# Feature-major x tiles made by transposing DMAs, and two banks each for keys and values, in an eight-core linear-attention and feed-forward kernel

### Which function is being tuned?

```python
xn = layernorm(x)                              # x: (4, 4096, 2048) f32
q, k, v = xn @ Wq.T + bq, xn @ Wk.T + bk, xn @ Wv.T + bv   # 16 query heads, 4 key/value heads of 128
sq, sk = elu(q) + 1, elu(k) + 1                # keys and values repeated 4 times over the heads
kv    = einsum('bhsd,bhse->bhde', sk, v)       # summed over the whole sequence
norm  = einsum('bhsd,bhd->bhs', sq, sk.sum(axis=2))
attn  = einsum('bhsd,bhde->bhse', sq, kv) / (norm[..., None] + 1e-6)
s     = attn @ Wo.T
hid   = relu(xn @ sign(up).T * up_scale)       # 8192 hidden
g     = silu(hid @ sign(down).T * down_scale * output_scale)
y     = x + s * g
```

### What does the change do?

The 512 TensorE transposes, their identity and DVE's 32 copies are gone. In their place SP's queue issues one transposing DMA per tile, from SBUF to SBUF, as soon as ACT has normalized the tile; it is issued between the loads of x, one of which now follows each transpose. The two bank pairs that the transposes had used become a second bank each for keys and values, so TensorE may be one tile further ahead of DVE. Two of the seven jobs of the key/value stage move, one to the query stage and one to the output projection, and steps in the later stages shift a little with them. The query stage now waits for the last key and value sums, since its banks lie where those were.

```diff
-JOBS_AT_TILE = [3, 6, 10, 13, 17, 20, 24]
-JOBS_AT_QUERY = [1, 4, 7, 10, 13, 16, 19, 25]
-JOBS_AT_OUT = [2, 7, 12, 17, 22, 27, 37]
+JOBS_AT_TILE = [5, 9, 14, 18, 23]
+JOBS_AT_QUERY = [1, 4, 6, 9, 11, 14, 16, 21, 26]
+JOBS_AT_OUT = [2, 7, 11, 16, 20, 25, 34, 43]
...
-            def transposes(st):
-                e.wait_ge(xn_s, st + 1)
...
-                for dc in range(DC):
-                    mm = e.transpose(ps_tr[st % 2][:, dc * 128:(dc + 1) * 128],
-                                     xn_tm[st % 4][:, dc * 128:(dc + 1) * 128], ident[:])
-                mm.then_inc(tr_s, 1)
...
             for st in range(NSUB):
-                if 1 <= st < NSUB - 1:
-                    transposes(st + 1)
                 xd = xn_dst(st)
-                e.wait_ge(fm_s, st + 1)
-                if st >= 1:
-                    e.wait_ge(kb_s, st)
+                e.wait_ge(tr_in[st % 4], 16 * (st // 4 + 1))
+                if st >= 2:
+                    e.wait_ge(kb_s, st - 1)
...
-                    mm = e.matmul(ps_k[:, :], xd[:, dc, :], wkb[:, dc * KD:(dc + 1) * KD],
+                    mm = e.matmul(ps_k[st % 2][:, :], xd[:, dc, :],
+                                  wkb[:, dc * KD:(dc + 1) * KD],
...
-            def to_features(st):
-                e.wait_ge(tr_s, st + 1)
-                if st >= NOWN + 4:
-                    e.wait_ge(vps_s, st - 3)
-                e.tensor_copy(xn_dst(st), ps_tr[st % 2][:, :].rearrange(
-                    "p (d t) -> p d t", d=DC)).then_inc(fm_s, 1)
...
                 if st >= 4:
-                    e.wait_ge(tr_s, st - 3)
+                    e.wait_ge(tr_in[sl], 16 * (st // 4))
                 e.activation(xn_tm[sl], x_t[sl], AF.Identity,
...
+            def transpose(st):
+                e.wait_ge(xn_s, st + 1)
+                if st >= NOWN + 4:
+                    e.wait_ge(vps_s, st - 3)
+                e.dma_start_transpose(out=xn_dst(st), in_=xn_tm[st % 4]).then_inc(
+                    tr_in[st % 4], 16)
...
             x_load(0)
+            transpose(0)
             e.wait_ge(wk_in[1], 16)
             x_load(1)
             e.wait_ge(wk_in[3], 16)
             x_load(2)
+            transpose(1)
             e.wait_ge(wv_in[1], 16)
             x_load(3)
+            transpose(2)
             e.wait_ge(wv_in[3], 16)
-            for st in range(NSUB):
-                if st + 4 < NSUB:
-                    x_load(st + 4)
+            x_load(4)
+            transpose(3)
+            x_load(5)
+            x_load(6)
+            for st in range(4, NSUB):
+                transpose(st)
+                if st + 3 < NSUB:
+                    x_load(st + 3)
```

More of the change, by code:

```diff
@@ L136, in sb @@
             return top.enter_context(nc.sbuf_tensor(name, shape, dt))
-        ident = sb("ident", [128, 128], BF16)
         kvb = sb("kvb", [128, KD], BF16)
@@ L258, in build @@
         with ExitStack() as pa:
[L259 to L262, removed]
+            ps_k = [pa.enter_context(nc.psum_tensor(f"ps_k{i}", [128, 512], F32))
+                    for i in range(2)]
+            ps_v = [pa.enter_context(nc.psum_tensor(f"ps_v{i}", [128, 512], F32))
+                    for i in range(2)]
             ps_kv = pa.enter_context(nc.psum_tensor("ps_kv", [128, KD], F32))
@@ L284, in build @@
         smalls_in = sem("smalls_in")
-        ident_s = sem("ident_s")
         ones_s = sem("ones_s")
@@ L296, in build @@
         xn_s = sem("xn_s")
-        tr_s = sem("tr_s")
-        fm_s = sem("fm_s")
+        tr_in = [sem(f"tr_in{i}") for i in range(4)]
         kps_s = sem("kps_s")
@@ L398, in kv_sum @@
                 mm.then_inc(kv_s, 1)
-            transposes(0)
             for st in range(NSUB):
-                if 1 <= st < NSUB - 1:
-                    transposes(st + 1)
                 xd = xn_dst(st)
-                e.wait_ge(fm_s, st + 1)
-                if st >= 1:
-                    e.wait_ge(kb_s, st)
+                e.wait_ge(tr_in[st % 4], 16 * (st // 4 + 1))
+                if st >= 2:
+                    e.wait_ge(kb_s, st - 1)
                 for dc in range(DC):
@@ L410, in tensor_program @@
                         e.wait_ge(wk_in[dc // 4], 16)
-                    mm = e.matmul(ps_k[:, :], xd[:, dc, :], wkb[:, dc * KD:(dc + 1) * KD],
+                    mm = e.matmul(ps_k[st % 2][:, :], xd[:, dc, :],
+                                  wkb[:, dc * KD:(dc + 1) * KD],
                                   start=(dc == 0), stop=(dc == DC - 1))
                 mm.then_inc(kps_s, 1)
[L414 to L417, removed]
+                if st >= 2:
+                    e.wait_ge(vt_s, st - 1)
                 for dc in range(DC):
@@ L420, in tensor_program @@
                         e.wait_ge(wv_in[dc // 4], 16)
-                    mm = e.matmul(ps_v[:, :], xd[:, dc, :], wvb[:, dc * KD:(dc + 1) * KD],
+                    mm = e.matmul(ps_v[st % 2][:, :], xd[:, dc, :],
+                                  wvb[:, dc * KD:(dc + 1) * KD],
                                   start=(dc == 0), stop=(dc == DC - 1))
@@ L433, in query_unit @@
                 elif a == 0:
-                    e.wait_ge(fm_s, NSUB)
+                    e.wait_ge(kb_s, NSUB)
+                else:
+                    e.wait_ge(vt_s, NSUB)
                 for dc in range(DC):
@@ L676, in vector_program @@
             ln_shift(0)
-            to_features(0)
             for st in range(1, 3):
@@ L682, in vector_program @@
                 p = st % 2
-                if st + 1 < NSUB:
-                    to_features(st + 1)
                 if st + 3 < NSUB:
@@ L691, in vector_program @@
                     e.wait_ge(sk_s, st - 1)
-                e.tensor_tensor(kb[p], ps_k[:, :], bk_bc, ALU.add).then_inc(kb_s, 1)
+                e.tensor_tensor(kb[p], ps_k[p][:, :], bk_bc, ALU.add).then_inc(kb_s, 1)
                 e.wait_ge(kb_s, st + 1)
@@ L705, in vector_program @@
                 e.wait_ge(vps_s, st + 1)
-                e.tensor_tensor(v_t[p], ps_v[:, :], bv_bc, ALU.add).then_inc(vt_s, 1)
+                e.tensor_tensor(v_t[p], ps_v[p][:, :], bv_bc, ALU.add).then_inc(vt_s, 1)
                 if st - 5 in JOBS_AT_TILE:
@@ L1190, in scalar_program @@
                         job_sign(JWO + JOBS_AT_OUT.index(m - 4 - half), half)
-                if 56 <= m < 60:
-                    sign(0, m - 56)
+                if 59 <= m < 63:
+                    sign(0, m - 59)
             for c in range(NCH):
@@ L1281, in gpsimd_program @@
                 e.dma_start(wkb[:, cols], wk_cm[:, cols]).then_inc(wk_in[i], 16)
[L1282 to L1286, removed]
             for i in range(4):
@@ L1290, in gpsimd_program @@
             for j in range(JQ):
-                e.wait_ge(fm_s, JOBS_AT_TILE[j] + 1)
+                e.wait_ge(kps_s, JOBS_AT_TILE[j])
                 job_load(j)
@@ L1446, in sync_program @@
             x_load(2)
+            transpose(1)
             e.wait_ge(wv_in[1], 16)
             x_load(3)
+            transpose(2)
             e.wait_ge(wv_in[3], 16)
-            for st in range(NSUB):
-                if st + 4 < NSUB:
-                    x_load(st + 4)
+            x_load(4)
[6 more added lines that the diff above has]
+                    x_load(st + 3)
             for m in range(NWO):
                 s_store(m)
-                if m >= 36 and m % 2 == 0 and m < 50:
-                    keep_block1((m - 36) // 2)
+                if m >= 31 and m % 2 == 1 and m < 45:
+                    keep_block1((m - 31) // 2)
             for c in range(NCH):
```

### Where does the old version spend its time?

One profiled execution on the slowest core, in us unless ns is written; L12 is line 12 of the kernel. 1 busy time (PEld: TensorE's weight loads), 2 busy tenths in 40 slices (PEclk: granted clock), 3 DMA queues, 4 the chain that ended last, 5 costly groups with the idle time before them and its releaser, 6 DMA issues.

```text
span 2345.9 us, 32300 instructions; the slowest of 8 cores (2328.4 to 2345.9 us)
## 1 busy us (share of the span) xinstructions
PE 2284.4 (97%) x10988; PEld 1056.5 (45%) x11136; DVE 1217.2 (52%) x1779; ACT 872.3 (37%) x995; POOL 178.0 (8%) x326
## 2 busy tenths in 40 slices
PE   4999999999999999999999999999999999999998
PEld 1555544444444444444444444444444444444443
DVE  3788856653123355565534463536544443356265
ACT  2454436654332666666500010036655551000001
POOL 0010111110110011111100000000000000000000
PEclk9999999999999999999999999999999999999999
DMA  8688647775888799878553454678854426335426
GB/s 216 170 193 199 126 72 120 121 112 98 159 153 236 143 176 180 150 129 153 105 175 112 135 153 128 225 163 170 184 112 90 89 47 180 112 121 152 145 79 191
DMA packets 155870, 338.50 MB, mean 144 GB/s; under 512 B 15296, under 2 KB 72640, under 8 KB 145216
## 3 DMA queue, kind: packets, MB, share of 16 engines
q0 software_dynamic: 58368, 151.02, 38.7%
q1 hardware_dynamic: 95472, 177.25, 24.7%
q10 hardware_dynamic: 1872, 8.17, 1.0%
HBM read 383.56 MB, written 74.45 MB: 195 GB/s over the span
## 4 chain that ended last, share of the span: by engine, by line
PE 87%; DMA 8%; issue 1%; DVE 1%; ACT 1%; SPq 1%; POOL 0%; DVEq 0%; ACTq 0%; POOLq 0%
PE psc L581 31%; PE psc L451 29%; PE psc L437 9%; PE ps_k L411 5%; PE psc L541 5%; PE ps_v L421 5%; DMA sS<-big 4%; DMA ring<-up_pre 2%; DMA big<-wv_cm 1%; PE psc L597 1%; PE ps_tr L380 1%; PE psc L519 1%; PE psc L514 1%; DMA dS<-big 1%; PE ps_kv L394 0%
## 5 line engine op out<-in xcount | busy, mean ns | idle before, releaser
L451 PE MATMUL psc<-big 128*128 128x512 bf16 x2509 | 562.5, 380 | 10.8 <-ACT big L1154 6.5
L581 PE MATMUL psc<-ring 128*128 128x512 fp8e4 x2432 | 526.2, 379 | 0.0
L451 PEld LDWEIGHTS psc<-big 128*128 128x128 bf16 x2560 | 250.2, 98 | 313.0 <-issue 13.5
L581 PEld LDWEIGHTS psc<-ring 128*128 128x128 bf16 x2432 | 237.9, 98 | 287.0
L1116 ACT ACTIVATE ring<-ring 128x2048 bf16<-128x2048 bf16 x128 | 238.4, 1907 | 25.3 <-DMA ring<-up_pre 25.3
L451 PE MATMUL psc<-big,ring 128*128 128x512 bf16 x1003 | 229.7, 379 | 1.1
L775 DVE TENSOR_TENSOR big<-ring 128x1024 bf16<-128x1024 bf16 x320 | 203.0, 686 | 47.1 <-PE psc L541 21.0
L437 PE MATMUL psc<-big,ring 128*128 128x512 bf16 x1003 | 224.8, 379 | 1.1
L581 PE MATMUL psc<-ring,big 128*128 128x512 fp8e4 x1024 | 222.3, 379 | 0.0
L1123 ACT ACTIVATE big<-big,os_bc 128x512 f32<-128x512 f32 x64 | 42.5, 713 | 447.9 <-DVE big L868 447.9
L581 PEld LDWEIGHTS psc<-ring,big 128*128 128x128 bf16 x1024 | 100.2, 98 | 120.8
(11 more groups left out here) (93 smaller groups left out, 1963.9 us busy)
## 6 DMA issues: line engine op xcount, KB each, us to landing
ring<-up_pre POOLq DMA_DIRECT2D x128, 512.0 KB, 9.9
ring<-dS SPq DMA_DIRECT2D x216, 256.0 KB, 3.3
big<-dn_pre POOLq DMA_DIRECT2D x20, 1024.0 KB, 10.3
big<-x_own SPq DMA_DIRECT2D x16, 1024.0 KB, 6.8
big<-x_oth SPq DMA_DIRECT2D x16, 1024.0 KB, 7.2
big<-x_own SPq DMA_DIRECT2D x64, 256.0 KB, 6.0
y<-big SPq DMA_DIRECT2D x64, 256.0 KB, 4.5
ring<-dn_pre POOLq DMA_DIRECT2D x12, 1024.0 KB, 10.4
```

What stands on the lines that cost most here:

```text
L451: mm = e.matmul(bank[:, :], weights[:, w_col + dc * 128:w_col + (dc + 1) * 128], acts[:, start_col + dc * step:start_col + dc * step + 512 ...
L581: mm = e.matmul(banks[t][:, :], acts[:, kk, t * 128:(t + 1) * 128], dslot[dpos(K)][:, kk * 512:(kk + 1) * 512], start=(u == 0 and kk == 0) ...
```

### How long did it take before?

| what | value |
|---|---|
| time, median of 3 runs | 2349.34 us (2348.93 to 2350.74) |
| the profiled execution's own time | 2347.41 us |
| its span, slowest core | 2345.9 us (cores: 2328.4 to 2345.9 us) |
| TensorE busy over the span | 2284.4 us (97%) |
| VectorE, ScalarE busy | 1217.2 us (52%), 872.3 us (37%) |
| 100 to 150 us: TensorE, VectorE, ScalarE busy of 50 us | 49.68, 43.84, 27.52 us |
| 150 to 200 us: DMA engines' mean busy share | 0.88 |
| 250 to 300 us: the same | 0.58 |
| granted TensorE clock, slowest core | 0.996 of full speed; 0.74 from 40 to 60 us |

### Did it help?

Slower: a run takes 3.0% more time than it did.

The kernel became slower: 2426.4 to 2427.9 us against 2348.9 to 2350.7 us, a ratio of 1.030 (95% interval 1.025 to 1.036); the medians lie about 78 us apart. Some executions of any of these kernels are slower, mostly with one half of the chip at a lower clock; they are left out of every range given here, and only the trace with x on ScalarE's queue is of such an execution (2554.7 us).

What follows compares the result with a forecast made beforehand. TensorE was taken to set the key/value stage's pace, with the DMA engines tight but fitting. 29 tiles times 0.96 us is 28 us; 2349 less 28 gives about 2321 us, range 2308 to 2405 us.

Steps and rivals of the forecast that it cites:

- The gain: Key/value stage: TensorE's transposes, 0.96 us of each 8.12 us tile, leave the path; 29 tiles give 28 us.
- The start: First key/value tiles: second banks could win up to a tile, the transposes' landing could take it back; nothing counted.
- The step that failed: DMA engines, key/value stage: 1.7 us per 512 KB transpose, 49 us for 29; 84% over 250 us, so it fits.
- The strongest way to the other side: Key/value stage: transposing well under plain-load rate; at 5 us a tile takes about 10.5 us, the kernel about 2415 us.
- The bound that it named: Key/value stage: above roughly 3 us of all 16 engines per transpose, the DMA engines set the pace.
- The jobs that move: Two jobs leaving the key/value stage go to stages where TensorE has the say too; no cost counted.

### Why was the prediction wrong?

It said faster, 2321 us in a range up to 2405 us; 2427 us was measured.

- The gain, right in kind. TensorE's transposes were on the path: in the key/value stage a tile without them is 7.23 us long when nothing stalls, where it was 8.12. That is 0.89 us, a little less than the 0.96 us counted for each of 29 tiles, 28 us in all. But with plain copies of the same size in place of the transposing DMAs the stage ended only 13 us earlier than in the kernel before. The start, for which nothing was counted, took back the rest. The first tiles now wait for x, normalizing and a DMA in turn: with plain copies the eighth tile's keys began at 110.4 us, where the kernel before began them at 102.4, and from there on every tile gained about 0.89 us.
- The step that failed: pricing a transpose at the rate of plain loads, 1.7 us of the DMA engines, and adding its share to those of the other queues, 84% over 250 us, so that it fits. The first half was off by a size: alone, a transpose took 2.8 us of the engines. With that the same sum gives 241 us of transfers (160 for the other queues, 81 for 29 transposes) for the 222 us that the stage was to last, so the DMA engines would have set the pace, at 8.3 us for a tile, and the kernel would have been some 6 us slower, not 78. The second half was wrong in kind. Shares cannot be added where transfers hold each other up: with one load on GpSimd's queue beside it a transpose took over 20 us to land in place of 4.3, and the load 22.0 us where such loads took 10.0 to 12.5 us in the kernel before.
- The main cause of the loss is this collision of a transposing DMA with the transfers of another queue. With the eight loads of GpSimd's queue left out of the stage, and the transposing DMAs kept, the kernel took 2349.0 to 2361.3 us; with the loads kept and plain copies in place of the transposes, 2347.0 to 2355.0 us. Either partner removed, the loss is gone. With the loads of x moved to a third queue, so that they too ran beside the transposes, the kernel took 2508 to 2543 us; with plain copies in that same kernel 2355 to 2363 us. That x stands in line behind the transposes on SP's queue is not the cause: with GpSimd's loads left out it stood there still, and nothing was lost.
- "The strongest way to the other side" had the direction and nearly the time, 2415 us, by a transpose that takes 5 us of the engines. Its reason, a low rate of transposing by itself, is not what was found: alone a transpose took 2.8 us. That the time came near is luck. The bound that it named, roughly 3 us, does not follow from the prediction's own sum either: the other queues' 160 us leave 62 of 222 us, or 2.1 us for each of 29 transposes.
- The jobs that move were said to go where TensorE has the say and so to cost nothing. Alone, in the kernel before, the lists and their shifted steps cost 14 us (2363.1 to 2368.0 us): TensorE waited 15.6 us in the output projection for ScalarE's evictions, where the kernel before waits 2.3 us. So even without the collision the change would not have paid: with plain copies in place of the transposing DMAs the time behind the key/value stage was 2054 us in the mean of the cores, where it was 2035 us before, and that takes back the stage's 13 us.

The Trainium skill, page "Advanced Engine Details and Errata", section "X-Bar Transpose (TRN2)", says that transposing DMAs are as fast as regular ones. By this case's traces that holds for a transpose alone only against copies cut as finely. Its packets took 2.8 us of the engines for 512 KB; those of a plain copy took 2.6 us in the same 256 bytes, but 1.4 us in 4 KB. So the 1.7 us were too low mainly by the size of the packets. Beside another queue, with over 20 us to landing, it does not hold.

### What carries over to other kernels?

Before moving transposes to the DMA engines, look at what other queues move in the same stretch, and measure one transpose alone and one beside such a transfer; busy shares of queues may only be added for transfers that do not hold each other up. Keep what must run beside transposing DMAs on the queue that issues them, in line (here the later loads of x landed in 8.4 us in line and in 19.9 us from a queue of their own), or move it to a stage without them. And price the end of the stage that gains against the stage that receives the moved work, even where TensorE looks like the limit of both.

### What did the runs show that was not expected?

- A transposing DMA and a transfer of another queue slow each other: 145 GB/s, against 248 GB/s with plain copies beside the same load. The loss is not spread over all packets: a few of the loads' packets are held for up to 12.2 us while most take their usual time. How the two block each other inside the engines no run here shows. The first transpose, issued at 14.4 us beside the key and value weights, held SP's queue for 22.4 us, but it is no example of this: a plain copy at 15.5 us in the same place took 24.4 us to land. The Trainium skill, page "DMA: Bandwidth & Descriptors", section "Rules for kernel authors", says of a transpose next to ordinary DMAs that it needs nothing. It says so in a rule against corrupted results; for the time, the runs here say that it needs distance.
- The issue of a transpose holds the queue: 1.9 us at the least, 6.1 us in the median and 23.2 us at the most in the kernel after, where the plain copies' issue took 0.55 us in the median.
- After a long wait TensorE runs slowly at first. Idle from 131 to 143 us, it had a granted clock of 0.50 of full speed (1.2 of 2.4 GHz) from 134 to 145 us and 1.00 again from 147 us; the keys in that stretch took 5.42 us, the next ones 3.48 us. After each of the ten waits the keys took 5.1 to 6.5 us, so a wait costs about 2 us more than itself. From 300 to 350 us, with two such waits, the mean granted clock was 0.76.
